# Two graph layers with layer norms on 8 cores: units and epsilons moved to VectorE, six second norms to GpSimd, the least value carried in a column, 17 warm-ups, all orders rewritten

## The chip, the cores and the metric

The kernel runs on the 8 cores of one Trainium2 chip. Each core computes one of 8 batch elements by itself; nothing is exchanged between cores. The metric is the device time of the slowest core, in microseconds. Before the change its median is 76.7 us over 3 runs (76.4, 76.7 and 79.2).

## The reference

For each batch element `x` is 1024 x 256 and `adj` is a sparse 1024 x 1024 matrix, all fp32:

```python
def _layernorm(x, axis=-1, eps=1e-05):
    return (x - m) / jnp.sqrt(v + eps)        # m, v: mean and variance over axis
# layer 0
t = jnp.einsum('bnm,bmf->bnf', a, x)
out = jax.nn.relu(jnp.einsum('bnf,fd->bnd', t, kernel)) * mask   # mask: rows of x that are not all zero
x = _layernorm(x + out)
# layer 1
agg = jnp.einsum('bij,bjf->bif', adj, x) / jnp.maximum(deg, EPS) # deg: row sums of adj
out = jax.nn.relu(jnp.einsum('bnf,of->bno', jnp.concatenate([x, agg], axis=2), W))
x = _layernorm(x + out)
```

## The kernel before

The 1024 rows of a core are 8 tiles of 128, numbered 0 to 7. First `y = x K` is computed from the transposed `x` in four pieces of 256 rows (`xt`, in fp32 or as a rounded part and a rest). Then layer 0 aggregates: for each tile i of the result, 8 blocks of the adjacency by y. Tile 0 uses plain fp32 matmuls (`aggregate_plain`, L315); tiles 1 to 7 use three fp16 products, high by high (L337), high by low (L343) and low by high (L349), into one bank. VectorE adds x, takes the statistics, ScalarE takes the root, VectorE its inverse, and GpSimd writes the normed tile `x1` (`norm0`, L209). ScalarE and VectorE split `x1` in a high and a low part, SyncE's queue transposes both by DMA (L166), and TensorE multiplies by the weights (`project_uz`, L403, L404, L410). That gives u (for the tile itself) and z (to be aggregated). Layer 1 aggregates z in the same way (`aggregate1`, L370 to L372), the last tile in three parts of 128, 64 and 64 columns (`aggregate1_last`, L381 to L383). VectorE divides by the degree and adds u (L820), adds x1 (`residual`, L825), takes statistics, and norms (`norm1`, L768); SyncE stores in four pieces: tiles 0 to 3, 4 and 5, 6, and 7.

The fp16 parts need a scale, a power of two for each adjacency tile and for the weights. ScalarE sums magnitudes of a tile (`abs_adj`, L574, `abs_w`, L579), TensorE sums them over partitions with a column of constants `down` (`sum_magnitudes`, L302) and adds a least value by a second matmul (L303), VectorE cuts the exponent out (`set_scale`, L713), GpSimd writes the high part `adj_h` (`adj_high`, L193), and VectorE the low part `adj_l` (`adj_low`, L729). Tile 1 goes first, tile 0 last. From scale and the scale of y come a unit for each tile (`units`, L199) and its epsilon (`epsilon`, L204), seven each, on GpSimd. The unit is needed by `x_scaled` on ScalarE, the epsilon by the first root.

Everything is written for one engine at a time: each engine has a list of calls, executed in that order, with semaphores between them. There is no scheduler: whoever stands first in a list and waits holds up all behind it. The order in each list was written out in advance. At the program's start TensorE has no input yet and runs `WARM_UPS` = 20 matmuls of 256 columns on zeros (L429); then comes piece 0 of `project_y` (L255), which waits for `xt[0]` and `k_in`, and piece 1, which waits for `xt[1]`. `transpose_x` (L391) makes x tiles 0 and 1 out of `xt[0]`. `top_across` (L416), `top_everywhere` (L422), `sum_x` (L295) and `end_sum_x` (L425) produce the scale of y.

Of the kernel before, what the change touches and what calls it, by code (L numbers as in the profile page):

```python
# [4 lines left out]
P = 128  # L5


def graph_layers(nc: bass.Bass, adjt: bass.AP, x: bass.AP, xt: bass.AP, k0: bass.AP, w1: bass.AP, out: bass.AP):
# [22 lines left out]
    WARM_UPS = 20  # L31
# [12 lines left out]
    with ctx:  # L44
# [15 lines left out]
        down, least, least_y = sb("down", [P, P], bf16), sb("least", [P, 1], bf16), sb("least_y", [P, 1], bf16)  # L60
        ones_row = sb("ones_row", [1, P])
        k_in, w_in = sb("k_in", [P, FT, F]), sb("w_in", [P, FT, 2 * F])
# [6 lines left out]
        adj_in = sb("adj_in", [P, T, N])  # L69
        adj_h, adj_l = sb("adj_h", [P, T, N], fp16), sb("adj_l", [P, T, N], fp16)  # L70
        w_h, w_l = sb("w_h", [P, FT, 2 * F], fp16), sb("w_l", [P, FT, 2 * F], fp16)
# [6 lines left out]
        u, v, pre1, res = sb("u", [P, T, F]), sb("v", [P, T, F]), sb("pre1", [P, T, F]), sb("res", [P, T, F])  # L78
# [3 lines left out]
        std, rstd, less_mean = sb("std", [P, 2, T]), sb("rstd", [P, 2, T]), sb("less_mean", [P, T])  # L82
# [20 lines left out]

        def pair(p):
            return slice(PER * p, PER * (p + 1))
# [14 lines left out]
        xt_loaded, adj_loaded, x_loaded = sems("xt_loaded", PIECES), sems("adj_loaded", T), sem("x_loaded")  # L120
        warm_ready, ident_zero, ident_ready, consts = sem("warm_ready"), sem("ident_zero"), sem("ident_ready"), sem("consts")
# [7 lines left out]
        up_ready, eps0_ready, xup_ready, inv_w_ready = sem("up_ready"), sem("eps0_ready"), sem("xup_ready"), sem("inv_w_ready")  # L129
        y_done, yh_ready, yl_ready = sem("y_done"), sem("yh_ready"), sem("yl_ready")  # L130
        adjh_ready, adjl_ready, wh_ready, wl_ready = sem("adjh_ready"), sem("adjl_ready"), sem("wh_ready"), sem("wl_ready")
        agg0_done, pre0_first, pre0_ready, less_ready, x1_ready = sem("agg0_done"), sem("pre0_first"), sem("pre0_ready"), sem("less_ready"), sem("x1_ready")
# [5 lines left out]
        agg1_done, v_ready, pre1_ready, out_ready = sem("agg1_done"), sem("v_ready"), sem("pre1_ready"), sem("out_ready")  # L138
        stats_ready, moments_ready, std_ready, rstd_ready = (sems(n, 2) for n in ("stats_ready", "moments_ready", "std_ready", "rstd_ready"))

        STORES = [(0, T // 2), (T // 2, T - 2), (T - 2, T - 1), (T - 1, T)]
# [4 lines left out]
        def _(sp):  # L146
# [3 lines left out]
            def load_adj(i):  # L150
                sp.dma_start(adj_in[:, i], adjt[i]).then_inc(adj_loaded[i], 16)
# [6 lines left out]
            sp.dma_start(w_in[:], w1).then_inc(w_loaded, 16)  # L158
# [16 lines left out]
        def _(pool):  # L175
# [8 lines left out]
            nc.gpsimd.memset(least[:], LEAST / P).then_inc(consts, 1)  # L184
# [4 lines left out]
            nc.gpsimd.memset(col(eps0, 0), LN_EPS / X1_UP ** 2).then_inc(eps0_ready, 1)  # L189

            def adj_high(i):
                pool.wait_ge(scale_ready[i], 1)
                nc.gpsimd.tensor_scalar(adj_h[:, i], adj_in[:, i], col(scale, i), 1.0, ALU.mult, ALU.mult).then_inc(adjh_ready, 1)  # L193

            def units(i):

                pool.wait_ge(ys_ready, 1)
                pool.wait_ge(scale_ready[i], 1)
                nc.gpsimd.tensor_scalar(col(up, i), col(scale, i), y_s[:], 1.0, ALU.mult, ALU.mult).then_inc(up_ready, 1)  # L199

            def epsilon(i):

                pool.wait_ge(up_ready, i)
                nc.gpsimd.tensor_scalar(col(eps0, i), col(up, i), col(up, i), LN_EPS / X1_UP ** 2, ALU.mult, ALU.mult).then_inc(eps0_ready, 1)  # L204
# [13 lines left out]
            units(1)  # L218
# [855 lines left out]
```

## Time and profile before

| what | value |
|---|---|
| median of 3 runs | 76.7 us (76.4 to 79.2) |
| profiled execution, its own time | 76.84 us |
| its span, slowest core (core 3) | 74.1 us |
| spans of all cores | 73.1 to 74.1 us |
| TensorE (PE) busy | 67.1 us, 91% of the span, 578 matmuls |
| VectorE (DVE) busy | 50.9 us, 69% |
| ScalarE (ACT) busy | 34.9 us, 47% |
| GpSimd (POOL) busy | 25.8 us, 35% |
| chain that ended last | PE 74%, DMA 9%, DVE 9%, POOL 2% |

The span is from the first to the last instruction of the slowest core; the 2.7 us between span and time lie around it. The chain is the work that ended last, followed back from the end: three quarters of it are matmuls. Of the 40 slices of the span, TensorE's busy digit is 9 in all but the first three, the sixth and ninth of the start, and the last three. The page's own remark holds here: matmuls are pipelined and their ends modelled, so the distance between two starts is the cost of one, and the duration is longer than that.

### The profile page before, as it was taken

The numbers are of one execution on the slowest core, as the hardware profiler recorded it, in microseconds if no ns is written. First come the engines' busy times: TensorE is split into PE (matmuls) and PEld (weight loads), VectorE is DVE, ScalarE is ACT, GpSimd is POOL, SyncE is SP. The second block draws the span as 40 slices with busy tenths as digits, with TensorE's granted clock in tenths as the row PEclk, the third lists the DMA queues.
The fourth block names the chain that finished last, engine by engine and source line by source line (L and its number), as shares of the span: only waits on it lengthen the run. The fifth ranks groups of instructions, "written<-read, shape, count | busy, mean of one in ns | idle before, by whom it ended". The sixth has DMA issues, their size and how long they took to land.

```text
span 74.1 us, 1610 instructions; the slowest of 8 cores (73.1 to 74.1 us)
## 1 busy us (share of the span) xinstructions
PE 67.1 (91%) x578; PEld 53.7 (73%) x578; DVE 50.9 (69%) x161; ACT 34.9 (47%) x83; POOL 25.8 (35%) x47
## 2 busy tenths in 40 slices
PE   4997599998999999999999999999999999999600
PEld 3784479986888888577877776657578888889500
DVE  0062047898599769999699668762031999997970
ACT  6260572995948897279803554444240023040110
POOL 5000330008999970699999209200000000000000
PEclk9999999999999999999999999999999999999996
DMA  0897999999999863000203033370000000008412
GB/s 7 268 145 207 277 283 312 343 352 303 332 285 347 310 131 73 9 9 16 55 0 71 5 69 73 67 78 5 0 0 0 0 9 0 0 0 274 150 53 93
DMA packets 7096, 9.28 MB, mean 125 GB/s; under 512 B 4656, under 2 KB 4912, under 8 KB 6960
## 3 DMA queue, kind: packets, MB, share of 16 engines
q1 hardware_dynamic: 7088, 9.18, 44.6%
q8 instruction: 4, 0.07, 0.5%
q14 instruction: 4, 0.03, 0.3%
HBM read 7.08 MB, written 1.05 MB: 110 GB/s over the span
## 4 chain that ended last, share of the span: by engine, by line
PE 74%; DMA 9%; DVE 9%; POOL 2%; issue 1%; SPq 1%; ACT 0%; DVEq 0%; POOLq 0%
PE agg_ps L337 9%; DMA xt_in<-xt 9%; PE agg_ps L349 9%; PE agg_ps L343 8%; PE uz_ps L410 5%; PE uz_ps L404 5%; PE uz_ps L403 5%; PE agg_ps L371 4%; PE agg_ps L370 4%; PE agg_ps L372 4%; PE uz_ps L255 3%; DVE y_l L723 3%; PE tr_ps L370 2%; PE sum_ps L371 2%; PE tr_ps L372 2%; PE tr_ps L371 2%
## 5 line engine op out<-in xcount | busy, mean ns | idle before, releaser
L614 ACT ACTIVATE std<-moments,eps 128x1 f32<-128x1 f32 x16 | 4.7, 293 | 20.8 <-DVE moments L756 20.8
L193 POOL TENSOR_SCALAR adj_h<-adj_in,scale 128x1024 f16<-128x1024 f32 x8 | 8.9, 1114 | 9.0 <-DVE scale L713 8.9
L729 DVE SCALAR_TENSOR_TENSOR adj_l<-adj_in,scale,adj_h 128x1024 f16<-128x1024 f32 x8 | 10.2, 1276 | 0.2 <-POOL adj_h L193 0.2
L574 ACT ACTIVATE adj_l<-adj_in 128x1024 bf16<-128x1024 f32 x8 | 8.3, 1041 | 0.0
L349 PE MATMUL agg_ps<-y_h,adj_l 128*128 128x257 f16 x56 | 8.1, 273 | 0.0
L337 PE MATMUL agg_ps<-y_h,adj_h 128*128 128x257 f16 x56 | 7.7, 273 | 0.2 <-POOL adj_h L193 0.2
L209 POOL TENSOR_SCALAR x<-pre,less_mean,rstd 128x256 f32<-128x256 f32 x8 | 6.5, 818 | 3.9 <-DVE rstd L764 2.8
L343 PE MATMUL agg_ps<-y_l,adj_h 128*128 128x256 f16 x56 | 7.7, 272 | 0.0
L782 DVE SCALAR_TENSOR_TENSOR z_l<-uz_ps,z_h 128x256 f16<-128x256 f32 x8 | 3.4, 419 | 5.5 <-ACT z_h L623 5.4
L371 PE MATMUL agg_ps<-z_l,adj_h 128*128 128x256 f16 x24 | 6.5, 273 | 0.0
L372 PE MATMUL agg_ps<-z_h,adj_l 128*128 128x256 f16 x24 | 6.5, 273 | 0.0
L370 PE MATMUL agg_ps<-z_h,adj_h 128*128 128x256 f16 x24 | 6.5, 272 | 0.0
L337 PEld LDWEIGHTS agg_ps<-y_h,adj_h 128*128 128x128 f16 x56 | 5.2, 97 | 1.7 <-POOL adj_h L193 0.6
L751 DVE BATCH_NORM_STATS2 stats<-pre 128x6 f32<-128x256 f32 x15 | 6.2, 419 | 0.1
L404 PE MATMUL uz_ps<-w_h,x1t 128*128 128x512 f16 x16 | 6.1, 379 | 0.0
L403 PE MATMUL uz_ps<-w_h,x1t 128*128 128x512 f16 x16 | 6.1, 379 | 0.0
L343 PEld LDWEIGHTS agg_ps<-y_l,adj_h 128*128 128x128 f16 x56 | 5.3, 97 | 0.9
L349 PEld LDWEIGHTS agg_ps<-y_h,adj_l 128*128 128x128 f16 x56 | 5.3, 98 | 0.7
L623 ACT ACTIVATE z_h<-uz_ps 128x256 f16<-128x256 f32 x8 | 3.0, 381 | 5.7 <-PE uz_ps L410 5.7
L255 PE MATMUL uz_ps<-k_in,xt_in 128*128 128x256 f32 x16 | 4.3, 392 | 1.3 <-DMA xt_in<-xt 1.3
L429 PE MATMUL agg_ps<-warm 128*128 128x256 f16 x20 | 4.0, 391 | 1.1 <-DVE warm L884 1.1
L410 PE MATMUL uz_ps<-w_l,x1t 128*128 128x512 f16 x16 | 4.8, 379 | 0.0
(130 smaller groups left out, 168.2 us busy)
## 6 DMA issues: line engine op xcount, KB each, us to landing
adj_in<-adjt SPq DMA_DIRECT2D x8, 512.0 KB, 12.4
xt_in<-xt SPq DMA_DIRECT2D x4, 256.0 KB, 6.5
x_in<-x SPq DMA_DIRECT2D x1, 1024.0 KB, 15.5
w_in<-w SPq DMA_DIRECT2D x1, 512.0 KB, 11.6
out<-res SPq DMA_DIRECT2D x1, 512.0 KB, 3.4
k_in<-k SPq DMA_DIRECT2D x1, 256.0 KB, 2.8
out<-res SPq DMA_DIRECT2D x1, 256.0 KB, 2.7
out<-res SPq DMA_DIRECT2D x2, 128.0 KB, 1.9
```

The source lines that it names most:

```text
L193: nc.gpsimd.tensor_scalar(adj_h[:, i], adj_in[:, i], col(scale, i), 1.0, ALU.mult, ALU.mult).then_inc(adjh_ready, 1)
L337: nc.tensor.matmul(agg_ps[i % 3][:, 0:F + 1], adj_block(adj_h, i, k), y_h[:, k, 0:F + 1], start=(k == 0), stop=False)
L343: nc.tensor.matmul(agg_ps[i % 3][:, 0:F], adj_block(adj_h, i, k), y_l[:, k], start=False, stop=False)
L349: last = nc.tensor.matmul(agg_ps[i % 3][:, 0:F + 1], adj_block(adj_l, i, k), y_h[:, k, 0:F + 1], start=False, stop=(k == T - 1))
L370: nc.tensor.matmul(bank[:, 0:F], adj_block(adj_h, i, k), z_h[:, k], start=(k == 0), stop=False)
L371: nc.tensor.matmul(bank[:, 0:F], adj_block(adj_h, i, k), z_l[:, k], start=False, stop=False)
L372: last = nc.tensor.matmul(bank[:, 0:F], adj_block(adj_l, i, k), z_h[:, k], start=False, stop=(k == T - 1))
L403: nc.tensor.matmul(uz_ps[i % 2][:], x1t[:, i, 0, k], w_h[:, k], start=(k == 0), stop=False)
L404: nc.tensor.matmul(uz_ps[i % 2][:], x1t[:, i, 1, k], w_h[:, k], start=False, stop=False)
L410: last = nc.tensor.matmul(uz_ps[i % 2][:], x1t[:, i, 0, k], w_l[:, k], start=False, stop=(k == FT - 1))
L574: nc.scalar.activation(adj_l[:, i].bitcast(bf16), adj_in[:, i], ACT.Abs, accum_out=col(mag, i)).then_inc(mag_ready[i], 1)
L729: nc.vector.scalar_tensor_tensor(adj_l[:, i], adj_in[:, i], col(scale, i), adj_h[:, i], ALU.mult, ALU.subtract).then_inc(adjl_ready, 1)
```

## The change

- `units` and `epsilon` (seven calls each) move from GpSimd to VectorE; GpSimd keeps the memset of epsilon 0, which has its own semaphore now.
- `negate_mean` (eight calls on VectorE) goes; `norm0` on GpSimd subtracts the mean itself.
- `norm1` of tiles 0 to 5 moves from VectorE to the end of GpSimd's list; VectorE keeps those of tiles 6 and 7. The first two stores wait for GpSimd.
- The least value is written in an extra column behind each adjacency tile and behind the weights, and ScalarE's sum takes it in (1025 elements for 1024); the second matmul of each of the nine `sum_magnitudes` goes.
- `WARM_UPS` is 17 for 20. `v` uses the memory of `pre0`.
- The lists of TensorE, VectorE, ScalarE and GpSimd have a new order.

```diff
-    WARM_UPS = 20
+    PAD = 16
+    WARM_UPS = 17
...
-        adj_in = sb("adj_in", [P, T, N])
+        adj_in = sb("adj_in", [P, T, N + PAD])
...
-                sp.wait_ge(out_ready, end)
+                sp.wait_ge(first_out if end <= POOL_NORMS else out_ready, end if end <= POOL_NORMS else end - POOL_NORMS)
...
+            nc.gpsimd.memset(adj_in[:, :, N:N + 1], LEAST / P).then_inc(least_ready, 1)
+            nc.gpsimd.memset(w_in[:, FT * 2 * F:FT * 2 * F + 1], LEAST / P).then_inc(least_ready, 1)
...
             def norm0(i):
                 pool.wait_ge(rstd_ready[0], i + 1)
-                pool.wait_ge(less_ready, i + 1)
-                nc.gpsimd.tensor_scalar(x1[:, i], pre0[:, i], col(less_mean, i), rstd[:, 0, i:i + 1], ALU.add, ALU.mult).then_inc(x1_ready, 1)
+                nc.gpsimd.tensor_scalar(x1[:, i], pre0[:, i], moments[:, 0, i, 0:1], rstd[:, 0, i:i + 1], ALU.subtract, ALU.mult).then_inc(x1_ready, 1)
+
+            def norm1(i):
+                pool.wait_ge(rstd_ready[1], i + 1)
+                nc.gpsimd.tensor_scalar(res[:, i], pre1[:, i], moments[:, 1, i, 0:1], rstd[:, 1, i:i + 1], ALU.subtract, ALU.mult).then_inc(first_out, 1)
...
-                nc.tensor.matmul(col(sum_ps, c), down[:], col(mag, c), start=True, stop=False)
-                nc.tensor.matmul(col(sum_ps, c), down[:], least[:], start=False, stop=True).then_inc(sum_done[c], 1)
+                nc.tensor.matmul(col(sum_ps, c), down[:], col(mag, c), start=True, stop=True).then_inc(sum_done[c], 1)
...
                 act.wait_ge(adj_loaded[i], 16)
+                act.wait_ge(least_ready, 2)
-                    nc.scalar.activation(adj_l[:, i].bitcast(bf16), adj_in[:, i], ACT.Abs, accum_out=col(mag, i)).then_inc(mag_ready[i], 1)
+                    nc.scalar.activation(adj_l[:, i, 0:N + 1].bitcast(bf16), adj_in[:, i, 0:N + 1], ACT.Abs, accum_out=col(mag, i)).then_inc(mag_ready[i], 1)
...
+            def units(i):
+                dve.wait_ge(ys_ready, 1)
+                dve.wait_ge(scale_ready[i], 1)
+                nc.vector.tensor_scalar(col(up, i), col(scale, i), y_s[:], None, ALU.mult).then_inc(up_ready, 1)
...
+            def epsilon(i):
+                dve.wait_ge(up_ready, i)
+                nc.vector.tensor_scalar(col(eps0, i), col(up, i), col(up, i), LN_EPS / X1_UP ** 2, ALU.mult, ALU.mult).then_inc(eps0_ready, 1)
```

**TensorE, the start.** The names are the banks written and the tiles read: `warm` is a warm-up, `k_in,xt_in` is `project_y`, `ident,xt_in` is `transpose_x`, `k_row,ones_row` is `top_everywhere`. Before:

```order
L429 MATMUL agg_ps<-warm 128x256 x20
L255 MATMUL uz_ps<-k_in,xt_in 128x256 x2
L416 MATMUL agg_ps<-ident,k_mag 1x128
L255 MATMUL uz_ps<-k_in,xt_in 128x256 x4
L391 MATMUL agg_ps<-ident,xt_in 128x128 x2
L422 MATMUL agg_ps<-k_row,ones_row 128x128
```

Now:

```order
L421 MATMUL agg_ps<-warm 128x256 x17
L248 MATMUL uz_ps<-k_in,xt_in 128x256 x2
L408 MATMUL agg_ps<-ident,k_mag 1x128
L383 MATMUL agg_ps<-ident,xt_in 128x128 x2
L248 MATMUL uz_ps<-k_in,xt_in 128x256 x2
L414 MATMUL agg_ps<-k_row,ones_row 128x128
L248 MATMUL uz_ps<-k_in,xt_in 128x256 x4
```

The four matmuls of one row before are two of piece 0 and two of piece 1, the first that need `xt[1]`. The transposes and `top_everywhere` stood behind them and stand ahead of them now.

**VectorE, the second norms.** This is the stretch from tile 3's division to tile 6's; `rdeg,u` is a division, `pre<-v,x` a residual (now `pre<-pre,x`), `res` a norm. Before:

```order
L825 SCALAR_TENSOR_TENSOR pre<-v,x 128x256
L764 RECIPROCAL rstd<-std 128x1
L751 BN_STATS stats<-pre 128x6
L768 TENSOR_SCALAR res<-pre,moments,rstd 128x256 x2
L764 RECIPROCAL rstd<-std 128x1
L820 SCALAR_TENSOR_TENSOR v<-agg_ps,rdeg,u 128x256
L825 SCALAR_TENSOR_TENSOR pre<-v,x 128x256
L768 TENSOR_SCALAR res<-pre,moments,rstd 128x256
```

Now:

```order
L748 BN_STATS stats<-pre 128x6
L824 SCALAR_TENSOR_TENSOR pre<-agg_ps,rdeg,u 128x256 x2
L768 RECIPROCAL rstd<-std 128x1
L753 BN_AGGR moments<-stats 128x2
L829 SCALAR_TENSOR_TENSOR pre<-pre,x 128x256
L768 RECIPROCAL rstd<-std 128x1
L829 SCALAR_TENSOR_TENSOR pre<-pre,x 128x256
```

The `res` rows are gone from here. The first GpSimd norm may run from the first `rstd` row on, beside the residuals of tiles 4 and 5.

**ScalarE, adjacency tiles 5 to 7.** `adj_in` is `abs_adj`, `x_in,up` is `x_scaled`, `x_parts` is the high part of `x1`. Now:

```order
L616 ACTIVATE x_parts<-x 128x256
L568 ACTIVATE adj_l,mag<-adj_in 128x1025
L599 ACTIVATE x_up<-x_in,up 128x256
L568 ACTIVATE adj_l,mag<-adj_in 128x1025
L599 ACTIVATE x_up<-x_in,up 128x256 x2
L568 ACTIVATE adj_l,mag<-adj_in 128x1025
```

The last of these rows is tile 7. Before it stood behind the roots of tiles 2 and 3 and behind tile 0. On TensorE its `sum_magnitudes` now follows `project_uz` of tile 0, just behind that of tile 6; before, 33 further matmuls lay between them.

## Rows read from the trace of the kernel before

**Rows 1.** Cores: us from first to last instruction, mean granted TensorE clock.

```profile
core 1: 73.7 us, clock 0.984
...
core 3: 74.1 us, clock 0.991
core 4: 73.1 us, clock 1.000
core 5: 73.8 us, clock 0.993
```

**Rows 2.** Waits of TensorE on core 3: us in total, times, longest.

```profile
PE agg_ps L337 <- POOL adj_h L193: 0.2, 1, 0.2
```

**Rows 3.** Timeline of TensorE, core 3: start, us, line, tiles, count, idle before.

```profile
1.06 4.02 PE L429 MATMUL agg_ps<-warm 128*128 128x256 f16 x20 [1.06 <-DVE warm L884]
4.91 1.03 PE L255 MATMUL uz_ps<-k_in,xt_in 128*128 128x256 f32 x4
8.21 1.13 PE L255 MATMUL uz_ps<-k_in,xt_in 128*128 128x256 f32 x4 [1.30 <-DMA xt_in<-xt]
9.18 0.38 PE L391 MATMUL agg_ps<-ident,xt_in 128*128 128x128 f32 x2
9.49 0.48 PE L422 MATMUL agg_ps<-k_row,ones_row 1*128 1x128 f32 x2
9.90 1.13 PE L255 MATMUL uz_ps<-k_in,xt_in 128*128 128x256 f32 x4
31.19 0.17 PE L302 MATMUL sum_ps<-mag,down 128*128 128x1 bf16 x1
31.22 0.16 PE L303 MATMUL sum_ps<-least,down 128*128 128x1 bf16 x1
31.25 1.05 PE L337 MATMUL agg_ps<-y_h,adj_h 128*128 128x257 f16 x8
```

**Rows 4.** Timeline of TensorE, core 1, around the first `project_y`.

```profile
3.38 2.13 PE L429 MATMUL agg_ps<-warm 128*128 128x256 f16 x9
5.30 1.60 PE L255 MATMUL uz_ps<-k_in,xt_in 128*128 128x256 f32 x4
```

**Rows 5.** Timeline of TensorE, core 5.

```profile
5.51 1.13 PE L255 MATMUL uz_ps<-k_in,xt_in 128*128 128x256 f32 x4 [0.45 <-DMA xt_in<-xt]
45.80 0.39 PE L403 MATMUL uz_ps<-w_h,x1t 128*128 128x512 f16 x1 [0.33 <-DMA x1t<-x_parts]
```

**Rows 6.** Busy us by stretch, core 3: PE, PEld, DVE, ACT, POOL, PEclk, DMA.

```profile
63.00:66.00 3.00, 3.00 (x30) 2.68 (x29) 2.93 (x11) 0.59 (x2) 0.00 (x0) 1.00 0.00 0
```

**Rows 7.** Timelines of DVE and POOL, core 3.

```profile
33.82 1.27 DVE L729 SCALAR_TENSOR_TENSOR adj_l<-adj_in,scale,adj_h 128x1024 f16<-128x1024 f32 x1
34.01 1.50 POOL L209 TENSOR_SCALAR x<-pre,less_mean,rstd 128x256 f32<-128x256 f32 x1
44.95 1.11 POOL L193 TENSOR_SCALAR adj_h<-adj_in,scale 128x1024 f16<-128x1024 f32 x1
44.96 0.15 DVE L760 TENSOR_SCALAR less_mean<-moments 128x1 f32<-128x1 f32 x1
45.59 0.74 DVE L778 TENSOR_TENSOR x_parts<-x,x_parts 128x256 f16<-128x256 f32 x1
62.03 0.72 DVE L768 TENSOR_SCALAR res<-pre,moments,rstd 128x256 f32<-128x256 f32 x2
68.36 0.35 DVE L830 SCALAR_TENSOR_TENSOR v<-tr_ps,rdeg,u 128x128 f32<-128x128 f32 x1 [0.20 <-PE tr_ps L383]
69.75 0.28 DVE L830 SCALAR_TENSOR_TENSOR v<-agg_ps,rdeg,u 128x64 f32<-128x64 f32 x1
71.40 0.41 DVE L768 TENSOR_SCALAR res<-pre,moments,rstd 128x256 f32<-128x256 f32 x1
```

**Rows 8.** Loads of the adjacency, core 3: issues of line L151, and time to landing.

```profile
L151 SPq DMA_DIRECT2D adj_in<-adjt x8: 429/658/1557, 3.1 to 10.0; - x8
DMA to landing us min/median/max: 8.3/12.4/17.9
```

More of the change, by code:

```diff
@@ L409, in project_uz_low @@
                 for k in range(FT):
-                    last = nc.tensor.matmul(uz_ps[i % 2][:], x1t[:, i, 0, k], w_l[:, k], start=False, stop=(k == FT - 1))
+                    last = nc.tensor.matmul(uz_ps[i % 2][:], x1t[:, i, 0, k], w_low_all[:, k], start=False, stop=(k == FT - 1))
                 last.then_inc(uz_done, 1)
@@ L450, in _ @@
             project_y_rests(3, 1)
+            aggregate_plain(0, 2)
             sum_rows(0)
-            aggregate_plain(0, 4)
-            sum_magnitudes(1)
             sum_rows(1)
@@ L480, in _ @@
+            high_y_low(3, 0, 8)
+            low_y_high(3, 0, 4)
+            high_y_high(4, 0, 4)
             low_y_high(2, 4, 8)
-            low_y_high(3, 0, 8)
-            high_y_high(4, 0, 8)
+            low_y_high(3, 4, 8)
+            sum_magnitudes(5)
+            high_y_high(4, 4, 8)
             high_y_low(4, 0, 8)
-            low_y_high(4, 0, 4)
-            sum_magnitudes(5)
-            low_y_high(4, 4, 8)
+            low_y_high(4, 0, 8)
+            sum_magnitudes(6)
             project_uz_high(0)
@@ L488, in _ @@
             project_uz_low(0)
-            sum_magnitudes(6)
+            sum_magnitudes(7)
             high_y_high(5, 0, 8)
+            high_y_high(6, 0, 8)
             high_y_low(5, 0, 4)
+            high_y_low(6, 0, 4)
+            high_y_low(5, 4, 8)
+            low_y_high(5, 0, 4)
+            high_y_low(6, 4, 8)
+            low_y_high(5, 4, 8)
             project_uz_high(1)
+            high_y_high(7, 0, 8)
             project_uz_low(1)
-            high_y_high(6, 0, 8)
-            high_y_low(5, 4, 8)
+            high_y_low(7, 0, 4)
@@ L927, in _ @@
             set_scale(5)
+            keep_degree(2)
+            units(5)
             add_x(2)
             sums(0, 2)
-            variance(0, 2)
-            add_x(3)
-            keep_degree(3)
-            negate_mean(2)
+            set_scale(6)
+            units(6)
+            add_x(3)
+            add_x(4)
+            epsilon(3)
+            keep_degree(3)
+            sums(0, 3)
+            x1_low(1)
+            variance(0, 2)
+            variance(0, 3)
+            adj_low(5)
+            keep_degree(4)
@@ L948, in _ @@
-            adj_low(5)
-            set_scale(7)
             adj_low(6)
+            inverse_root(0, 4)
+            x1_low(3)
             z_low(1)
-            negate_mean(4)
-            inverse_root(0, 4)
+            units(7)
             add_x(5)
             keep_degree(5)
+            adj_low(7)
+            x1_low(4)
+            keep_degree(6)
             sums(0, 5)
-            x1_low(3)
-            adj_low(7)
+            epsilon(5)
+            add_x(6)
             variance(0, 5)
+            epsilon(6)
@@ L960, in _ @@
+            inverse_root(0, 5)
             set_scale(0)
-            add_x(6)
+            degrees(1)
             sums(0, 6)
-            inverse_root(0, 5)
-            x1_low(4)
-            degrees(1)
-            negate_mean(5)
+            degrees(2)
             z_low(2)
+            epsilon(7)
+            add_x(7)
+            keep_degree(7)
+            sums(0, 7)
+            x1_low(5)
             variance(0, 6)
-            keep_degree(6)
-            x1_low(5)
-            negate_mean(6)
@@ L972, in _ @@
[L972 removed]
+            degrees(3)
+            variance(0, 7)
             inverse_root(0, 6)
[L974 to L978 removed]
+            adj_low(0)
+            z_low(3)
+            x1_low(6)
+            degrees(4)
+            z_low(4)
             inverse_root(0, 7)
[L980 to L982 removed]
             x1_low(7)
[L984 removed]
```

375 lines of the change are left out of this document (168 added, 207 removed).

## The prediction

> **What bounds the kernel now.** I read the spans of the cores first [rows 1]: they lie between 73.1 and 74.1 us, and the metric is the slowest. So a gain counts only if the slowest core has it, and the ranking may change. Next come TensorE's waits on core 3, the slowest, in the list of waits and in its timeline. There are three: 1.06 us until the warm-up data is written, 1.30 us for the second piece of `xt` [rows 3], 0.2 us for the first high part of the adjacency [rows 2]. From 18 us until the last aggregation, 69 us, it has no idle row. So for fifty microseconds no other engine's work is on the path; what is left is the start, TensorE's own matmuls, and a tail: from VectorE's last division at 69.75 to the end of its last norm, 71.40 + 0.41 = 71.81 [rows 7], 2.06 us, then the last store until 74.1. The reader should see that moving work among VectorE, ScalarE and GpSimd gains nothing by itself, unless one of them was about to hold up TensorE or is on the tail. The tail's calls from the last division on are the same, in the same order, before and after, so I leave it at 2.06 us plus the store.
>
> The sum is made against the profiled execution, 76.84 us for a span of 74.1. It is 0.14 above the median of 76.7; I subtract that at the end.
>
> **The change part by part.**
>
> *The second matmul of `sum_magnitudes`.* It starts 0.03 us behind the first and the next work starts 0.03 us behind it starts at 31.19, 31.22 and 31.25 [rows 3]. Nine of them: 9 x 0.03 = 0.27 us, all on TensorE's full stretch. ScalarE pays with one element more in 1024, nothing that can be seen. Gain 0.27 on every core.
>
> *The wait for the first high part.* TensorE had put the first tile-1 blocks between the plain blocks of tile 0 and waited 0.2 us there [rows 2]. Now all eight plain blocks stand ahead of them, and ScalarE takes tile 1's magnitudes two steps earlier. The wait should go: 0.20 on every core. What is late next is `sum_magnitudes` of tiles 2 and 3 (the first rival has its kind and its price).
>
> *Three warm-ups and the order of the start.* These three must be counted by core.
> Core 3: piece 0 of `project_y` starts at 4.91 and TensorE then stands 1.30 us until `xt[1]` lands, work resuming at 8.21 [rows 3]. Ending the warm-ups sooner only lengthens this wait: gain 0. But the two transposes (9.18 to 9.49, 0.31) and `top_everywhere` (9.49 to 9.90, 0.41) now stand ahead of it. Their data is there: `xt[0]`, and a row that VectorE makes from `top_across` while TensorE does the second half of piece 0. They fill 0.72 of the 1.30 us. Gain 0.72.
> Core 1: no wait at the start. Nine warm-ups start between 3.38 and 5.30, 0.213 us each, which for 256 columns is the 1.2 GHz level, though the granted clock in the rows reads 1.00 (or 0.98 over the span); the first four `project_y` instructions take 1.60, against 1.03 on core 3 [rows 3, 4]. So the pace doubled on core 1 about 6 us in, behind the warm-ups. Taking three out moves work 3 x 0.213 = 0.64 us ahead, but into time still at half pace if the rise comes at the same moment; it then does the work of 0.32 us. Bounds: 0 (the wait for `xt` takes over) and 0.64 (the rise moves along); I take 0.32. The cores that are not in the rows look like this one or wait for `xt[1]` like core 3, and are shorter than core 1.
> Core 5: it waits 0.45 us for `xt[0]` until 5.51 [rows 5], so fewer warm-ups give nothing, and `xt[1]` does not hold it up. It has a wait of 0.33 us for a transposed tile at 45.80, which may or may not return: gain 0 to 0.33; I take 0.15.
>
> *Units, epsilons and `negate_mean`.* VectorE loses eight instructions and gets fourteen of one column, 0.15 us each at most (the one at 44.96, [rows 7]): 6 x 0.15 = 0.9 us more, all before the second layer's divisions. GpSimd loses fourteen. TensorE runs without a pause there and covers both: I cost it at nothing. If that cover fails on a core, the price is up to the 0.9.
>
> *Six second norms.* VectorE loses 6 x 0.32 (two of them: 0.72 less the overlap of 0.08, halved [rows 7]) = 1.9 us from 62 us on. It was busy 2.93 of 3.00 us from 63 to 66 [rows 6] and yet reached the last division when TensorE's last matmuls were done: 69.75. So this is work off the path: gain 0, or at most the 0.1 us or so by which that division might have been late. GpSimd was idle there [rows 6]. The store of tiles 4 and 5 now waits for GpSimd's sixth norm; it costs nothing as long as it is issued ahead of the store of tile 6, whose norm stands behind the last division.
>
> GpSimd does not have such work for free, though. A norm on GpSimd (0.55 us when alone) took 1.50 us beside VectorE's low part, which ran its plain 1.27; and VectorE's difference of two SBUF tiles took 0.74 us for 0.42 while GpSimd wrote a high part from 44.95 to 46.06 [rows 7]: it ended 0.27 behind it. So the two hold each other up, whoever comes second, for as long as the first runs. The residuals, too, read two SBUF tiles, and now meet GpSimd's norms. By the rows, a residual may lose between 0 and 0.55 us, six times; VectorE has the 1.9 us that it gave away to pay with.
>
> The Trainium skill, in "SBUF — State Buffer" (section "SBUF: two separate sides"), says that the port pair shared by the two is an exclusive lock, held for the whole instruction by whoever starts first, where VectorE's instruction has two SBUF inputs. The trace agrees (1.50 and 0.74 above). By that rule taken at its worst, the sum would be that of the second rival below rather than mine.
>
> **The sum by core.** Spans before, less the terms:
> core 3: 74.1 - 0.27 - 0.20 - 0.72 = 72.9;
> core 1: 73.7 - 0.27 - 0.20 - 0.32 = 72.9;
> core 5: 73.8 - 0.27 - 0.20 - 0.15 = 73.2.
> The slowest is 73.2 us, 0.9 less than 74.1. So the profiled time would be 76.84 - 0.9 = 75.9, and the median **75.8 us**, 1.2% less. When pieces land varies from run to run by some tenths, so on its own this forecast spans 75.3 to 76.2.
>
> **The rivals.**
> *Stalls in the dense part (slightly less gain).* TensorE has had its slack taken out. Tile 7 of the adjacency lands at 10.0 + 17.9 = 27.9 us [rows 8]; its magnitudes are ready no sooner than 1.2 us behind, 29.1, and in ScalarE's list they stand behind tile 6 and two scalings of x: about 29.7. TensorE comes to its `sum_magnitudes` where tile 6's stood, 31.19 [rows 3], less what was gained: 31.19 - 1.19 = 30.0 on core 3. Only 0.3 us of slack, and all matmuls queue behind that one. A load that lands late, or the transposes late as on core 5 (0.33), costs 0.3 to 0.6 us here and there: 76.2 to 76.8, say 76.4. For it: core 5 showed such a wait already. Against: a fast core's stall only evens the cores out.
> *VectorE held up by the norms on GpSimd (slower).* Place: 62 to 69 us. If all six norms each hold up VectorE for their full 0.55 us, it loses 3.3 and gets 1.9 back, so it is 1.4 us later than before, with only 0.07 us of room in 3 [rows 6]: 75.9 + 1.4 = 77.3, slower than before. It decides from the point where the hold-ups exceed the 1.9 us given away, so at least four full ones. Against: the GpSimd norm waits for the residual as often as the other way round, and VectorE stood waiting for TensorE, 0.20 us, at the first division of tile 7 [rows 7].
> *The pace rises late (slower).* With 17 warm-ups TensorE is done at 1.06 + 17 x 0.213 = 4.7 us, and a core whose `xt[0]` lands at 5.5 [rows 5] idles 0.8 us for 0.45 before it. If the doubling of pace then comes at 9 or 10 us instead of 5 to 6, 4 us at half pace cost 2 us, less what waiting hides: 75.9 + 1.7 = 77.6. Against: core 5 had a pause of 0.45 and core 3 one of 1.3 with no slow matmul behind them [rows 3, 5].
> *All cores reach what the fastest can.* Core 4 takes 73.1 [rows 1]; less 0.27, 0.20 and 0.32 it is 72.3. If the new order brings every core there, the gain is 74.1 - 72.3 = 1.8: 75.0. For it: the start's waits are what sets the cores apart. Against: loads land by their own times.
>
> **How the numbers follow.** Forecast (75.3 to 76.2): 0.56. Stalls, 76.4: 0.17. Norms, 77.3: 0.08. Late pace, 77.6: 0.07. All cores fast, 75.0: 0.12. The range from 75.1 to 76.8 holds the forecast, the stalls, and the near edge of the last one, and leaves about 0.2 out. A measurement of this kernel can tell 2%, that is 1.5 us: below 75.2 is only the last case, 0.12; above 78.2 only the ends of the two slow ones, 0.04; within 2%: 0.84.
>
> **What would show it.** TensorE's waits should have neither the line of `adj_h` nor more than 0.6 us for `xt` on a core like core 3; L303 has no successor; the transposes stand ahead of the second piece. From 18 us to the last matmul there is no idle row, and the last matmul comes 0.9 us sooner on the slowest core. GpSimd's norms take 0.55 to 1 us and residuals 0.42, some longer, with VectorE still waiting for TensorE at the last divisions. The spread of spans narrows from 1.0 to some 0.5 us. The prediction is wrong if idle rows turn up at a `sum_magnitudes`, at L403's successor, or if the last division starts well behind the last matmul; or if `project_y` runs at half pace beyond 7 us.

## The result, and the profile after

The changed kernel takes 79.69 and 80.03 us, against 75.66 to 76.7 for the kernel before: a ratio of **1.047, 95% interval 1.029 to 1.066**. Run again later beside other versions it had 79.3 to 80.0, ratio 1.044 [1.036, 1.052]. I had predicted 75.8 us, 1.2% less than before. (Some executions run longer, with one die or one core well behind the others, and every comparison leaves them out.)

The profiled run took 79.69 us. First its cores, in the columns of [rows 1]:

```profile
core 3: 77.0 us, clock 0.976
core 4: 77.9 us, clock 0.977
...
core 7: 76.8 us, clock 0.970
```

All eight cores are longer by 3 to 5 us, so this is no accident of one core. The clock column is lower than in [rows 1], and it is a trap. Here are windows of core 4 (columns as in [rows 6]):

```profile
66.00:70.00 4.00, 4.00 (x84) 3.85 (x82) 3.65 (x18) 0.48 (x2) 4.00 (x4) 1.00 0.00 0
72.00:74.00 2.00, 0.00 (x0) 0.00 (x0) 0.83 (x2) 0.00 (x0) 1.39 (x2) 1.00 0.77 231
74.00:76.00 2.00, 0.00 (x0) 0.00 (x0) 0.00 (x0) 0.00 (x0) 0.00 (x0) 0.58 0.91 243
76.00:78.00 2.00, 0.00 (x0) 0.00 (x0) 0.00 (x0) 0.00 (x0) 0.00 (x0) 0.50 0.13 19
```

The granted clock is 1.00 as long as there are matmuls, and falls to a half near 74 us, about four microseconds after the last. The longer idle tail lowers the mean; the lower clock lengthens nothing. The rows show instead a GpSimd that is full (4.00 of 4.00 us) where it was idle in [rows 6], and a tail of four microseconds and more in which only the DMA engines work.

The tail in the timelines of core 4, engine by engine (TensorE, VectorE, GpSimd, SyncE):

```profile
70.08 0.19 PE L375 MATMUL agg_ps<-z_h,adj_l 128*128 128x64 f16 x1
...
70.39 0.28 DVE L834 SCALAR_TENSOR_TENSOR pre<-agg_ps,rdeg,u 128x64 f32<-128x64 f32 x1
...
72.17 0.69 DVE L772 TENSOR_SCALAR res<-pre,moments,rstd 128x256 f32<-128x256 f32 x1
...
65.69 7.70 POOL L210 TENSOR_SCALAR res<-pre,moments,rstd 128x256 f32<-128x256 f32 x6 [14.42 <-DVE rstd L768]
...
71.01 3.71 SPq L179 DMA_DIRECT2D out<-res  x4
```

GpSimd's six norms take 7.70 us and end at 73.39, VectorE's last ends at 72.86. SyncE issues the four stores in one list. The first (tiles 0 to 3) goes at 71.01, the second waits for the sixth GpSimd norm, and those of tiles 6 and 7 stand behind it. In the waits of SyncE (us in total, times, longest), and in the last pieces of the chain (start, us, what):

```profile
SPq L179 <- POOL res L210: 19.6, 2, 17.6
```

```profile
57.28 0.43 PE uz_ps L402 x2
59.49 0.50 DVE pre L824
...
65.03 0.48 DVE pre L824
65.52 0.08 DVE rstd L768
65.60 0.09 issue
65.69 4.10 POOL res L210 x3
69.78 1.20 POOLq L46
70.98 2.40 POOL res L210 x2
```

The chain ends on GpSimd, and TensorE's last piece in it is at 57.28, nearly thirteen microseconds ahead of its last matmul: on this chain nothing that TensorE does later sets the end. Before, TensorE was three quarters of the chain and had no idle row from 18 us to its last matmul. From the page, the reason (line, busy us, mean ns, idle before):

```profile
L206 POOL TENSOR_SCALAR x<-pre,moments,rstd 128x256 f32<-128x256 f32 x8 | 12.0, 1500 | 10.3 <-DVE rstd L768 10.3
L210 POOL TENSOR_SCALAR res<-pre,moments,rstd 128x256 f32<-128x256 f32 x6 | 7.7, 1294 | 14.4 <-DVE rstd L768 14.4
L395 PE MATMUL uz_ps<-w_h,x1t 128*128 128x512 f16 x16 | 6.1, 380 | 1.4 <-DMA x1t<-x_parts 1.4
L616 ACT ACTIVATE x_parts<-x 128x256 f16<-128x256 f32 x8 | 3.3, 415 | 6.9 <-POOL x L206 6.8
```

A norm on GpSimd takes 1.29 us and 1.50 us on average, where I had reckoned with 0.55. The last two rows are the other place: ScalarE waits 6.8 us for first norms, and TensorE 1.4 us for the transposed tile that they lead to. TensorE's idle stretches on core 4 behind the start, from its waits, and the longest in its timeline:

```profile
PE uz_ps L395 <- DMA x1t<-x_parts: 1.4, 2, 1.2
PE sum_ps L295 <- ACT adj_l L568: 0.6, 1, 0.6
```

```profile
28.93 0.16 PE L295 MATMUL sum_ps<-mag,down 128*128 128x1 bf16 x1
30.27 0.39 PE L395 MATMUL uz_ps<-w_h,x1t 128*128 128x512 f16 x1 [1.18 <-DMA x1t<-x_parts]
```

**The loss by place**, core 4 now against core 3 before (each the slowest): the last division stands at 70.39 for 69.75 [rows 7], +0.64. From there to the end of VectorE's last norm 2.47 for 2.06, +0.41. GpSimd's sixth norm ends 0.53 later still. From there to the end 4.5 for 2.3, +2.2: three stores, 512 KB, go behind the last norm in place of one of 128 KB. The sum is 3.8 = 77.9 - 74.1.

The times of these two executions differ by less, 79.69 - 76.84 = 2.85 us, since the part of the time that lies outside the slowest core's span also changed: 2.7 us before (76.84 - 74.1), 1.8 now (79.69 - 77.9). I had carried the 2.7 over as it was. Over all executions that are compared it is 1.75 to 2.97 for the kernel before and 1.79 to 1.83 for the change. No run shows what it consists of, so what an edit does to the cores is read from the spans below, beside the times.

### The profile page after: what moved, and what is told of

It is laid out like the page before. It is cut to its first block, busy times and chain, and to the rows that moved or that the text cites. A ratio compares the mean times of both kernels' runs of the same rounds, so it can differ in the third digit from the quotient of the medians.

```text
span 77.9 us, 1580 instructions; the slowest of 8 cores (76.8 to 77.9 us)
## 1 busy us (share of the span) xinstructions
PE 67.2 (86%) x566; PEld 53.5 (69%) x566; DVE 50.9 (65%) x161; ACT 34.9 (45%) x83; POOL 31.3 (40%) x40
## 4 chain that ended last, share of the span: by engine, by line
PE 34%; DMA 24%; DVE 16%; POOL 8%; ACT 3%; issue 3%; SPq 3%; POOLq 2%; DVEq 0%; ACTq 0%
DMA adj_in<-adjt 13%; DMA x1t<-x_parts 11%; POOL res L210 8%; PE agg_ps L329 7%; PE agg_ps L335 5%; PE agg_ps L307 3%; PE uz_ps L395 3%; DVE pre L824 3%; PE agg_ps L341 3%; DVE stats L748 3%; PE uz_ps L402 3%; PE uz_ps L396 3%; DVE x_parts L782 2%; SPq L155 2%; DVE pre L829 2%
## 5 line engine op out<-in xcount | busy, mean ns | idle before, releaser
L206 POOL TENSOR_SCALAR x<-pre,moments,rstd 128x256 f32<-128x256 f32 x8 | 12.0, 1500 | 10.3 <-DVE rstd L768 10.3
L210 POOL TENSOR_SCALAR res<-pre,moments,rstd 128x256 f32<-128x256 f32 x6 | 7.7, 1294 | 14.4 <-DVE rstd L768 14.4
L568 ACT ACTIVATE adj_l<-adj_in 128x1025 bf16<-128x1025 f32 x8 | 8.4, 1052 | 1.6 <-DMA adj_in<-adjt 1.6
L782 DVE TENSOR_TENSOR x_parts<-x,x_parts 128x256 f16<-128x256 f32 x8 | 4.8, 599 | 4.4 <-ACT x_parts L616 4.3
L395 PE MATMUL uz_ps<-w_h,x1t 128*128 128x512 f16 x16 | 6.1, 380 | 1.4 <-DMA x1t<-x_parts 1.4
L616 ACT ACTIVATE x_parts<-x 128x256 f16<-128x256 f32 x8 | 3.3, 415 | 6.9 <-POOL x L206 6.8
```

Source lines behind the costliest of these rows:

```text
L206: nc.gpsimd.tensor_scalar(x1[:, i], pre0[:, i], moments[:, 0, i, 0:1], rstd[:, 0, i:i + 1], ALU.subtract, ALU.mult).then_inc(x1_ready, 1)
L210: nc.gpsimd.tensor_scalar(res[:, i], pre1[:, i], moments[:, 1, i, 0:1], rstd[:, 1, i:i + 1], ALU.subtract, ALU.mult).then_inc(first_out, 1)
L395: nc.tensor.matmul(uz_ps[i % 2][:], x1t[:, i, 0, k], w_h[:, k], start=(k == 0), stop=False)
L568: nc.scalar.activation(adj_l[:, i, 0:N + 1].bitcast(bf16), adj_in[:, i, 0:N + 1], ACT.Abs, accum_out=col(mag, i)).then_inc(mag_ready[i], 1)
```

## The experiments

**Theory A:** on GpSimd, `tensor_scalar` with subtract as its first operation takes more than twice as long as with add. The diff did not only move norms, it turned `(pre + less_mean) * rstd` into `(pre - mean) * rstd`. **Rival B:** the operand is dear, a column read from `moments` at a stride, in place of one from `less_mean`. **Rival C:** the neighbour is dear, VectorE holding up GpSimd at the shared port.

### One instruction, eight forms

To the kernel before, eight instructions on the same tile were added on GpSimd, behind the last first-layer norm; their outputs are never read.

```diff
+nc.gpsimd.tensor_scalar(x_up[:, 0], pre0[:, 0], moments[:, 0, 0, 0:1], rstd[:, 0, 0:1], ALU.subtract, ALU.mult)
+nc.gpsimd.tensor_scalar(x_up[:, 1], pre0[:, 0], col(less_mean, 0), rstd[:, 0, 0:1], ALU.subtract, ALU.mult)
+nc.gpsimd.tensor_scalar(x_up[:, 2], pre0[:, 0], moments[:, 0, 0, 0:1], rstd[:, 0, 0:1], ALU.add, ALU.mult)
+nc.gpsimd.tensor_scalar(x_up[:, 3], pre0[:, 0], col(less_mean, 0), rstd[:, 0, 0:1], ALU.add, ALU.mult)
... (then mult, add; mult, subtract; subtract alone; add alone)
```

> The kernel before, with eight further GpSimd instructions of 128x256 fp32 at the end of its list, where GpSimd is idle; they write a tile that is dead by then, so the output is unchanged. They differ only in the two operations and in the source of the mean. Theory A (the operation): a norm that subtracts first takes about 1.21 us, whatever tile the mean is read from, and one that adds first 0.55 us. Theory B (the operand): the mean read out of the statistics' tile takes 1.21 us with either operation, and out of its own column 0.55 us. Theory C (the neighbour): all take 0.55 us when VectorE is idle, and longer only beside its two-input instructions. In all three the time stays that of the kernel before, within 1%.

The timeline of GpSimd, core 0, in the order of the edit:

```profile
46.15 1.23 POOL L247 TENSOR_SCALAR x_up<-pre,moments,rstd 128x256 f32<-128x256 f32 x1
47.37 1.99 POOL L248 TENSOR_SCALAR x_up<-pre,less_mean,rstd 128x256 f32<-128x256 f32 x1
49.35 0.55 POOL L249 TENSOR_SCALAR x_up<-pre,moments,rstd 128x256 f32<-128x256 f32 x1
49.88 0.55 POOL L250 TENSOR_SCALAR x_up<-pre,less_mean,rstd 128x256 f32<-128x256 f32 x1
50.42 0.55 POOL L251 TENSOR_SCALAR x_up<-pre,moments,rstd 128x256 f32<-128x256 f32 x1
50.95 1.22 POOL L252 TENSOR_SCALAR x_up<-pre,moments,rstd 128x256 f32<-128x256 f32 x1
52.16 0.93 POOL L253 TENSOR_SCALAR x_up<-pre,moments 128x256 f32<-128x256 f32 x1
53.08 0.92 POOL L254 TENSOR_SCALAR x_up<-pre,less_mean 128x256 f32<-128x256 f32 x1
```

Add with multiply is 0.55 us in either order and with either operand: L249 and L250 differ only in the operand. Subtract with multiply is 1.23 and 1.22. So it is the operation, B is out. The 1.99 of L248 stands beside VectorE's low part of an adjacency tile (46.99 to 48.27 on this core); that is C's effect, 0.77 on top, once. L252 runs while VectorE is idle and takes 1.22 all the same. The whole kernel took 75.94 us, since GpSimd has time there.

### Subtracting in the kernel before

```diff
-pool.wait_ge(less_ready, i + 1)
-nc.gpsimd.tensor_scalar(x1[:, i], pre0[:, i], col(less_mean, i), rstd[:, 0, i:i + 1], ALU.add, ALU.mult)
+nc.gpsimd.tensor_scalar(x1[:, i], pre0[:, i], moments[:, 0, i, 0:1], rstd[:, 0, i:i + 1], ALU.subtract, ALU.mult)
-negate_mean(0) ... negate_mean(7)
```

> The kernel before with one part of the change alone: the first norm on GpSimd subtracts the mean, and the eight negations on VectorE go. Theory A: each of the eight norms takes 1.21 us for 0.55, x1 of each tile is 0.7 us later or more, the transposes follow it, and since the order of before has no room for that, TensorE waits at the projections; 1.5 to 4 us slower than before. Theory C: no difference of the norms that is not there before, time within 1% of before.

Ratio to before 1.0083 [1.0029, 1.0137], 0.6 us; by the median core's span 74.5 for 73.3, 1.2 us. The eight norms average 1353 ns for 818, as A says, but I had their price on the path too high (1.5 to 4 us expected): they add 0.5 x 8 = 4 us of GpSimd, and on most cores TensorE loses 0.3 us more at `adj_h` and 0.3 once at `project_uz`; the rest is covered.

### Adding in the changed kernel

Both norms on GpSimd take a negated mean (a column each, 14 negations back on VectorE); all else is the change.

```diff
-nc.gpsimd.tensor_scalar(res[:, i], pre1[:, i], moments[:, 1, i, 0:1], rstd[:, 1, i:i + 1], ALU.subtract, ALU.mult)
+pool.wait_ge(less_ready[1], i + 1)
+nc.gpsimd.tensor_scalar(res[:, i], pre1[:, i], less_mean[:, 1, i:i + 1], rstd[:, 1, i:i + 1], ALU.add, ALU.mult)
... (the same for x1; negate_mean(0, 0) to (0, 7) and (1, 0) to (1, 5) on VectorE, each behind its variance)
```

> The changed kernel, but both norms on GpSimd add a negated mean; VectorE makes 14 negations of one column for it. Theory A: norms 0.55 us, the six second ones are done some 68 us in, the last stores do not wait for them, the slowest span is 72.5 to 73.5 us, 0.6 to 1.5 us less than before and 4 to 5 less than the changed kernel. Theory C (GpSimd and VectorE hold each other up in the tail, whatever the operation): the tail stays 2 us or more longer than before, span 76 us or more.

> The changed kernel with both norms on GpSimd adding a negated mean, as run before, in more rounds, since its ratio had an interval from 0.977 to 0.996. If the sum of the prediction's other steps holds (0.9 us), the ratio to before is 0.985 to 0.99. If part of them was luck, it lies above 0.995.

0.9866 [0.9767, 0.9964], and in five rounds 0.9933 [0.9903, 0.9962], 75.5 to 75.9 us. **The whole loss is gone, and the time is 0.5 us below that of the kernel before**: two operations in two lines, with the 14 negations that they need, were worth 4 us. The ratio lies between the marks set for the second run, 0.985 to 0.99 if the rest of the sum held and above 0.995 if not. Core 4 of the second run, GpSimd and VectorE:

```profile
64.16 3.31 POOL L214 TENSOR_SCALAR res<-pre,less_mean,rstd 128x256 f32<-128x256 f32 x5 [14.99 <-DVE rstd L776]
67.99 0.55 POOL L214 TENSOR_SCALAR res<-pre,less_mean,rstd 128x256 f32<-128x256 f32 x1 [0.52 <-DVE rstd L776]
...
70.45 0.41 DVE L780 TENSOR_SCALAR res<-pre,moments,rstd 128x256 f32<-128x256 f32 x1
```

GpSimd now waits 0.52 us for the sixth `rstd` and is done at 68.54, 2.3 us ahead of VectorE; the span is 73.2.

### The two halves apart

> The changed kernel in which only GpSimd's six second norms add a negated mean (six one-column negations on VectorE); the eight first norms still subtract. Theory A (subtract first costs GpSimd 1.22 us for 0.55, and the tail is where it hurts): the second norms are at 0.55 us again, so GpSimd is done before VectorE's last norm and no store waits for it; what is left is TensorE's waiting for x1t, some 1 to 1.5 us. Time 77.3 to 78.5 (the version that adds in both had 75.9, the change 79.7 to 80.0). Rival B (it is the first norms that make the loss, since TensorE's last matmul comes later): 78.8 to 80.0. Rival C (first norms cost nothing, TensorE has slack for them, as in the kernel before with subtracting norms, which lost only 0.6 us): 75.6 to 76.6.

> The changed kernel in which only the eight first norms add a negated mean; the six second norms on GpSimd subtract. Theory A: the sixth second norm ends some 1.5 to 2 us behind VectorE's last norm or near it, and the stores of tiles 4 to 7 wait for it: 77.0 to 78.3, with the last matmul back at 67.5 to 69. Rival B (the tail hides it, as the store of 256 KB goes out while VectorE finishes): 75.5 to 76.3. If A holds, the two halves (this and the one before) add up to about the 3.9 us between the change and the version that adds in both; if they overlap, each alone has less than its share or one of them all of it.

> The changed kernel once more, on the same chip as its halves, as their measure. Both theories: 79.2 to 80.3, span 77 to 78, last store held by GpSimd's sixth second norm.

Each is the version that adds, with one of the two lines put back to subtract. The table has the median time and, beside it, the median core's span in those runs and the mean of what lies outside the slowest span; the first row is from another session than the rest.

| first norms | second norms | time, us | ratio to before | median core, us | outside the span, us |
|---|---|---|---|---|---|
| add | add | 75.8 | 0.9933 [0.9903, 0.9962] | 73.0 | 2.26 |
| subtract | add | 76.7 | 1.0062 [1.0018, 1.0106] | 74.0 | 2.15 |
| add | subtract | 79.2 | 1.0389 [1.0328, 1.0450] | 75.6 | 1.80 |
| subtract | subtract (the change) | 79.6 | 1.0440 [1.0361, 1.0519] | 76.9 | 1.81 |

By the median core the halves are 1.0 and 2.6, together 3.6 of 3.9. In the session of the first row the kernel before had a median core of 73.25, in the other 73.55; counted from these the halves are 0.7 and 2.3, together 3.0 of 3.6. So they nearly add up. Six instructions in the tail cost more than eight in the middle, where TensorE's own work covers part of them.

Both times missed what I had expected. The first half is cheaper (76.7 for 77.3 to 78.5, at the edge of rival C): in its trace TensorE waits 0.9 to 1.3 us for `x1t` on three cores, 0.3 on three, and not at all on two. The second half is dearer than 77.0 to 78.3, and the reason stands further down. Core 3 of the second half alone, GpSimd and VectorE:

```profile
63.40 7.85 POOL L213 TENSOR_SCALAR res<-pre,moments,rstd 128x256 f32<-128x256 f32 x6 [14.93 <-DVE rstd L775]
...
69.75 0.41 DVE L779 TENSOR_SCALAR res<-pre,moments,rstd 128x256 f32<-128x256 f32 x1
```

GpSimd ends at 71.25 and VectorE at 70.16, 1.1 earlier; the span is 75.3, so the stores take 4.1 us behind the last norm, where before it was 2.3.

By the time the second half costs more (79.2 less 75.8 is 3.4), and that is a different matter. The time of the traced execution is set by a core at 77.3, two microseconds behind the median, and its start shows why:

```profile
core 0: 77.3 us, clock 0.981
core 1: 75.4 us, clock 0.977
```

```profile
1.06 3.81 PE L424 MATMUL agg_ps<-warm 128*128 128x256 f16 x17 [1.06 <-DVE warm L895]
5.46 2.08 PE L251 MATMUL uz_ps<-k_in,xt_in 128*128 128x256 f32 x4 [0.60 <-DMA xt_in<-xt]
7.33 0.42 PE L411 MATMUL agg_ps<-ident,k_mag 128*1 128x128 f32 x1
7.54 0.63 PE L386 MATMUL agg_ps<-ident,xt_in 128*128 128x128 f32 x2
7.97 1.78 PE L251 MATMUL uz_ps<-k_in,xt_in 128*128 128x256 f32 x4
```

After a pause of 0.60 us for `xt`, four instructions of `project_y` took 2.08 us and the next four 1.78, where 1.03 is the usual time: the pace of the 1.2 GHz level until about 9.7 us, though the rows' granted clock reads 1.00. That is the third rival of the prediction, at 2.08 + 1.78 - 2.06 = 1.8 us (predicted 1.7), on one core of eight. The three other executions of this version also have a slowest core at 77.3 to 77.7 beside a median of 75.5 to 76.1, but their starts were not traced.

A pause did not always bring it. Core 2 of the same execution had also needed 3.81 us for its warm-ups, waited longer, and ran at full pace:

```profile
5.58 1.13 PE L251 MATMUL uz_ps<-k_in,xt_in 128*128 128x256 f32 x4 [0.72 <-DMA xt_in<-xt]
```

The other traces have more of it than this one core. In the nine traces of versions with 17 warm-ups, 6 of 72 cores ran the second four instructions of `project_y` at half pace: core 0 here, core 0 of the version that subtracts in the first norms, cores 2 and 6 of the one with the stores reordered (next section), and one core each of the two with the second norms on VectorE (below). All six had needed 3.81 us for the warm-ups and then waited for `xt`, 0.60 to 2.32 us. Five of them are the slowest core of their execution, at 76.5 to 80.6 us, and the sixth the second slowest. In the five traces with 20 warm-ups it is 0 of 40 cores. The two traces of the change itself have none either (0 of 16), so this pace is no part of the loss by place above; it is a second price. The counts go with the shorter start, but they do not show it as the cause: the one pair of versions that differs in the warm-ups alone has it in neither trace.

### The stores in another order

```diff
-for first, end in STORES:
+for first, end in (STORES[0], STORES[2], STORES[3], STORES[1]):
```

> The changed kernel, all norms as they are, with the stores on SP in another order: tiles 0 to 3, then tile 6, tile 7, and last tiles 4 and 5, whose last norm is GpSimd's sixth. If the loss in the tail is the queueing of tiles 6 and 7 behind the wait for GpSimd, those two go out early and only one store of 256 KB follows the norm that ended at 73.4 of a span of 77.9; the store took about 3.3 us from issue to landing, so 0.5 to 1 us less than the change: 78.7 to 79.4. Rival: one store of 256 KB behind the last norm is as long as the three in a row, since their transfers overlap: same as the change, 79.2 to 80.3.

78.45 to 79.09 us (ratio 1.0326 [1.0227, 1.0425]), 0.8 below the change in the same session (0.4 by the median core, 76.45 for 76.85), though the intervals overlap. On core 0, which ran its start at full pace, GpSimd's norms end at 63.78 + 7.70 = 71.48 and the span is 75.5, so 4.0 us lie behind the last norm; on core 0 of the change it is 77.7 - (65.46 + 7.72) = 4.5. So the order of the queue looks like half a microsecond of the loss, as theory had it (78.7 to 79.4 us). The rest stays, since the last store is 256 KB in place of 128, and since 768 KB, the first of them issued at 69.10, still go out ahead of it.

### What the move of the norms, the column and the start are worth

> The changed kernel with all second norms back on VectorE, in the order that before had from the first division on; the first norms on GpSimd still subtract. It splits the loss between tail and dense part. Theory A: the tail's loss goes, the norms of layer 0 stay at 1.21 us: span 75.5 to 76.5, so 1.5 to 2 us less than the changed kernel, and 1.5 to 2 more than before. If the tail alone is the loss, the span is that of before, 74, or less.

Here the change has its second norms back on VectorE, in the order of the kernel before, and still subtracts in the first. There is only one time to compare, 77.19 us, median core 74.8; so it gives a direction. It is 2.4 to 2.7 us less than the change, where I had expected 1.5 to 2. The version with the same first norms and the six second ones on GpSimd, adding, has 76.7 and 74.0: the move itself seems to gain some 0.5 to 0.8 us, across two sessions.

> The changed kernel with the first norms adding a negated mean (0.55 us on GpSimd) and all second norms on VectorE, put between its other work in the order of the changed kernel. Against the kernel that adds in both places it shows what moving six norms to GpSimd is worth when they are not slow there. The prediction's step: 1.9 us of VectorE work off the path, worth 0 to 0.1 us, so the same time within 0.3 us. Rival: with TensorE's stretch shorter, VectorE is the one that is late for the last divisions, so this kernel is 0.5 to 1 us slower than the one that adds in both places.

1.0139 [1.0064, 1.0215], two times, 76.97 and 77.61: slower than before, and 1.5 us slower than the version that adds in both places, where I had expected the same time and the rival 0.5 to 1. The norms stand in an order of my own, and it is no clean measure. It has the sixth norm behind the last division; on core 3:

```profile
69.94 0.66 DVE L773 TENSOR_SCALAR res<-pre,moments,rstd 128x256 f32<-128x256 f32 x2
...
68.08 3.53 SPq L181 DMA_DIRECT2D out<-res  x4
```

The first store goes at 68.08, and all four in 3.5 us, where before they went from 66 us on. It fits what the change shows, on the other engine: a late norm holds back the stores behind it. How much of the 1.5 us that is was not measured.

```diff
-WARM_UPS = 17
+WARM_UPS = 20
```

> The same kernel with 20 warm-ups for 17. The prediction's step: 0.32 us more on cores that do not wait for the loads, nothing on the others; the slowest core 0.1 to 0.3 us later. Rival: the pace rises earlier with more warm-ups, so no difference or a gain.

With 20 warm-ups the adding version has 0.9904 [0.9869, 0.9940], 75.17 to 75.84 us but for one run, against 0.9933 with 17. The intervals overlap, but six of its eight times lie below the lowest of the seven with 17 (75.52), and the median core has 72.6 for 73.0. So taking three out gained nothing, and rather cost 0.3 us. This is the fastest version that was run: 0.7 us below the kernel before by the ratio, a change of under 1%, and the slowest span averages 73.2 for 73.8 us.

> The kernel before with two parts of the change alone: the least value in a column (nine matmuls of TensorE less), and the transposes of x tile 0 and the matmul that spreads the top of K moved ahead of the second piece of the projection. By the prediction's steps: 0.27 us less on every core, and up to 0.72 less on a core that waits for the second piece; ratio 0.990 to 0.997. If the loads bound the start anyway, only the 0.27.

The kernel before with only the least value as a column (nine matmuls fewer) and the transposes moved ahead:

```diff
-nc.tensor.matmul(col(sum_ps, c), down[:], col(mag, c), start=True, stop=False)
-nc.tensor.matmul(col(sum_ps, c), down[:], least[:], start=False, stop=True)
+nc.tensor.matmul(col(sum_ps, c), down[:], col(mag, c), start=True, stop=True)
... (adj_in and w_in a column wider; project_y(0, 1) and (1, 0) behind the transposes)
```

0.9922 [0.9891, 0.9952], 75.45 to 76.0 us. On core 3 `top_everywhere` starts at 6.87 and the next `project_y` at 7.29, with no wait for `xt`:

```profile
5.91 1.03 PE L261 MATMUL uz_ps<-k_in,xt_in 128*128 128x256 f32 x4
6.87 0.48 PE L427 MATMUL agg_ps<-k_row,ones_row 1*128 1x128 f32 x2
7.29 1.99 PE L261 MATMUL uz_ps<-k_in,xt_in 128*128 128x256 f32 x8
```

The time fell by 0.6 us, but the cores did not get faster by that. The slowest span averages 73.84 us over the nine executions and 73.82 over the 25 of the kernel before in the same session; the median core has 73.15 for 73.25. What fell is the part outside the span, 1.79 us for 2.40 on average. So these two parts are worth 0 to 0.1 us in the cores, where I had expected 0.27 on every core and up to 0.72 on some. The adding version's gain of 0.5 us is of the other kind: its slowest span averages 73.49, 0.3 less than before, and 73.21 with 20 warm-ups, 0.6 less.

## Why the prediction was wrong, step by step

**What failed: "six second norms", cost nothing.** The premises were right: GpSimd was idle there, and the store of tiles 4 and 5 waits for its sixth norm. I even wrote the condition, that it must end ahead of VectorE's. But the duration was 0.55 us, that of the add form, for an instruction with another first operation, and that form stood in no row of the trace. It should have been bounded. The nearest dearer row was the 1.50 us of the same engine and size [rows 7]: six of those from 65 us on end at 74, past VectorE's 71.8, and the case of a loss is on the table with a real weight. Measured: 1.29 on average, ending at 73.39, and 2.3 to 2.6 us on the median core.

**The same step, first norms.** I wrote that "GpSimd loses fourteen" small instructions and looked no further. It lost them and got 8 x (1.50 - 0.82) = 5.4 us more by the same change of operation. The price is 0.7 to 1.0 us on the median core, by way of `x1` and the transposes, with TensorE waiting 1.2 us at 29 us. "What is late next" was asked for `sum_magnitudes` only.

**A store queue is a path of its own.** The tail was left at 2.06 us and one store, since its calls are the same. It took 2.47, GpSimd's sixth norm 0.53 more, and behind that stood three stores, 512 KB, and 4.5 us in place of 2.3. Even the first store, 512 KB, which waits for GpSimd's fourth norm, left at 71.01. In the kernel before, on core 3:

```profile
66.16 6.01 SPq L171 DMA_DIRECT2D out<-res  x4
```

So a megabyte that had gone out over eight microseconds now went out in the last seven.

**The rivals.** "VectorE held up by the norms on GpSimd" had the right instructions and the right sign, and the wrong victim. VectorE's seven residuals average 412 ns, for 421 before, and those that met a norm on GpSimd lost nothing either: 0.39, 0.40 and 0.43 us on core 4. It was the stores that waited. The Trainium skill, "SBUF — State Buffer", section "SBUF: two separate sides", has the shared port pair as an exclusive lock, held by whoever starts first, where VectorE's instruction has two SBUF inputs. The trace agrees where VectorE came first: L248 took 1.99 us for 1.23 beside an adjacency low part, and GpSimd's first second-layer norm 1.69 beside two residuals. It does not agree where GpSimd came first in the tail: its second norm ran from 67.37 to 68.59, and the residual that started at 68.17 took its plain 0.43 us. The measurement decides, and here the port moved tenths. "The pace rises late" did happen, on 6 of 72 traced cores with 17 warm-ups, at about its predicted price, though not in the traces of the change. "Stalls in the dense part" was right in kind too: on six cores TensorE waits 0.3 to 1.0 us for ScalarE's magnitudes of tile 1, which wait for their load:

```profile
13.69 1.06 ACT L568 ACTIVATE adj_l<-adj_in 128x1025 bf16<-128x1025 f32 x1 [1.60 <-DMA adj_in<-adjt]
```

The place was another: tile 1 and not tile 7. So the wait for `adj_h` did go on six cores, as predicted, and on all six another stood in its place. Two of the signs that the prediction had set for being wrong were there, idle rows at a `sum_magnitudes` and at L403's successor (L395); and GpSimd's norms, put at 0.55 to 1 us, took 1.22 and more.

**What held, and what was luck.** In the change's first trace no core waits for `xt[1]` (in its second, one does, 1.02 us), and L303 has no successor. But the sum of the steps did not hold as reckoned. The second matmul and the start, 0.27 and 0.32 to 0.72, gave 0 to 0.1 in the spans when they were run together. The warm-ups, 0 to 0.32 for taking three out, went rather the other way. The units and epsilons on VectorE were costed at nothing; they were not run alone, and averaged 0.20 us each there for the 0.15 that I had put as the most. What the adding version gains in its spans, 0.3 to 0.6 us, must then come in good part from the rest of the change, the moved norms or the new orders, which I had at nothing. The one time with the norms back on VectorE points to the move; no run has the orders alone. Had the norms been written with add, the forecast (75.8) would have been met, by 75.8 and 75.4, but in part by luck: in that session the kernel before had 76.26 and not 76.7, so the gain was 0.5 us and not 0.9.

**Still open.** How much the move of the six norms is worth by itself (0.5 to 0.8 us, from one run); what the 1.8 to 3.0 us outside the span are, and why they differ from version to version; and why VectorE's last norm takes 0.69 to 0.71 us on every core of the change, where GpSimd's sixth starts in the same moment (73.39 - 1.22 = 72.17), and 0.41 when it does not.

## What to carry to other kernels

When work moves to another engine, or its expression is rearranged on the way, price the exact form (operation pair, operands, engine) from a row that has it; if no row does, take the dearest row of that size as one end of the range, and time the form by itself before the move: eight instructions with dead outputs settled it in one run. On GpSimd, write a difference as an addition of a negated column, and make the negation where it is cheap. In a tail, look at the list of stores as at an engine: the first entry that waits holds back all behind it, so what feeds an early entry must be early. And when versions differ by less than a microsecond, compare the cores' spans beside the times: one version here was 0.6 us faster by the time, with a slowest span no shorter.

## What was new about the hardware

- GpSimd's `tensor_scalar` on 128x256 float32: add with multiply 0.55 us in either order, subtract with multiply 1.22 to 1.23, multiply with subtract 1.22, and a **single** add or subtract 0.92 to 0.93, dearer than the two-operation form. The Trainium skill, "GPSIMD Engine Reference", section "Engine selection", calls elementwise work with one input "roughly line-rate" there. The 0.55 is near VectorE's 0.41 for a norm [rows 7]; the 1.22, with the same one input, is three times that, and the measurement decides.
- VectorE's norm subtracts too and takes 0.34 to 0.41 us, so the form that is dear on one engine need not be on the other.
- After 17 warm-ups in 3.81 us and a pause of 0.60 us, TensorE ran eight instructions of `project_y` at half pace on one core (2.08 and 1.78 us for four), and after the same warm-ups and a pause of 0.72 us at full pace on another core of the same execution (1.13). The rows' granted clock reads 1.00 on both, so here the pace is read from the instructions' times.
- The time of an execution less its slowest span was 1.8 us in every execution compared of the change, 2.2 to 2.3 in every one of the version that adds, and 1.75 to 2.97 in those of the kernel before.
